# Layer 1's bias in a graph network kernel: written into PSUM by ScalarE instead of multiplied in by TensorE

**Trace summary.** The page is one execution under the profiler, slowest core; times in us unless marked ns, Lnnn a source line. Parts: engine busy times, 40 slices in busy tenths (PEclk is TensorE's granted clock), DMA queues, the critical chain, the costliest instruction groups (busy, mean ns, idle before and its releaser), DMA issues.

```text
span 2779.9 us, 54664 instructions
## 1 busy us (share of the span) xinstructions
PE 2541.3 (91%) x14642; PEld 2100.9 (76%) x14642; DVE 2488.2 (90%) x5422; ACT 1635.6 (59%) x3558; POOL 1832.5 (66%) x1630
## 2 busy tenths in 40 slices
PE   0259999999999999999999999979999999999997
PEld 0048888888888888888888888857777777777775
DVE  4949999999999989999999999979999999999998
ACT  0037777777777767777777777734444444444443
POOL 2866666666666666666666666656666666666664
PEclk9979999999999999999999999989999999999999
DMA  5335555555555664444444444444444444444442
GB/s 89 99 123 171 170 178 171 167 178 171 169 176 175 167 160 173 172 177 171 169 177 173 167 176 176 160 128 146 136 139 136 136 135 135 134 132 129 125 115 60
DMA packets 231130, 419.77 MB, mean 151 GB/s; under 512 B 48596, under 2 KB 153172, under 8 KB 230716
## 3 DMA queue, kind: packets, MB, share of 16 engines
q1 hardware_dynamic: 176300, 315.35, 34.5%
q0 software_dynamic: 51200, 94.10, 13.5%
q10 hardware_dynamic: 3584, 9.83, 1.2%
HBM read 248.41 MB, written 181.85 MB: 155 GB/s over the span
## 4 chain that ended last, share of the span: by engine, by line
PE 59%; issue 20%; DVE 12%; DMA 4%; POOL 3%; DVEq 1%; ACT 1%; SPq 0%; POOLq 0%; ACTq 0%
PE psum L1032 19%; PE psum L1017 19%; PE psum L1003 6%; PE psum L1026 3%; PE psum L1014 3%; PE psum L1043 3%; PE psum L1054 3%; DVE st_e L969 3%; POOL onehot L454 2%; DMA trow<-typ_slots 2%; DVE work L879 2%; DMA out_y<-work 1%; DVE work L898 1%; DVE work L962 1%; DVE mv_e L978 1%
## 5 line engine op out<-in xcount | busy, mean ns | idle before, releaser
L482 POOL TENSOR_TENSOR xt_lo<-work,xt_hi 128x512 fp32r<-128x512 f32 x392 | 521.4, 1345 | 382.8 <-ACT xt_hi L570 382.8
L892 DVE SCALAR_TENSOR_TENSOR work<-work,psum 128x1024 f32<-128x1024 f32 x400 | 485.3, 1213 | 10.9 <-issue 10.8
L898 DVE TENSOR_REDUCE work<-work 128x256 f32<-128x1024 f32 x400 | 486.4, 1216 | 7.0
L1032 PE MATMUL psum<-root_hi,ht_lo 128*128 128x256 f32 x1568 | 442.3, 282 | 0.0
L1032 PE MATMUL psum<-root_lo,ht_hi 128*128 128x256 f32 x1568 | 441.5, 282 | 0.0
L1032 PE MATMUL psum<-root_hi,ht_hi 128*128 128x256 f32 x1568 | 439.7, 280 | 0.0
L580 ACT ACTIVATE work<-work,nb_d,rs_d 128x256 f32<-128x256 f32 (+1 forms) x784 | 407.6, 591 | 32.2 <-DVE nb_d L871 32.0
L558 ACT ACTIVATE ht_hi<-psum 128x512 fp32r<-128x512 f32 x392 | 233.9, 597 | 308.3 <-PE psum L1017 154.3
L1136 PE MATMUL psum<-root_sb,work 128*128 128x256 f32 x1600 | 380.4, 381 | 0.8 <-ACT work L650 0.8
L831 DVE SCALAR_TENSOR_TENSOR ht_lo<-psum,ht_hi 128x512 fp32r<-128x512 f32 x392 | 268.8, 686 | 85.6 <-ACT ht_hi L558 85.5
L469 POOL DMA_INDIRECT work<-agg,slot_ix x200 | 204.3, 1021 | 194.6 <-DVE work L943 185.9
(11 more groups left out here) (123 smaller groups left out, 5488.5 us busy)
## 6 DMA issues: line engine op xcount, KB each, us to landing
work<-in_x SPq DMA_DIRECT2D x195, 512.0 KB, 4.9
out_y<-work SPq DMA_DIRECT2D x195, 512.0 KB, 3.6
src_rows<-work SPq DMA_DIRECT2D x200, 128.0 KB, 3.0
agg<-work SPq DMA_DIRECT2D x200, 128.0 KB, 3.2
work<-src_rows SPq DMA_DIRECT2D x200, 128.0 KB, 2.1
work<-agg SPq DMA_DIRECT2D x200, 128.0 KB, 2.0
trow<-typ_slots ACTq DMA_DIRECT2D x31, 240.0 KB, 2.9
work<-in_x,src_sb POOLq DMA_INDIRECT x200, 3.1
```

The costliest lines, as they stand in the source:

```text
L482: nc.gpsimd.tensor_tensor(xt_lo[:, b, k, 0:4 * m], xt[:, k, 0:4 * m], xt_hi[:, b, k, 0:4 * m].bitcast(F32), ALU.subtract).then_inc(xt_spli ...
L892: nc.vector.scalar_tensor_tensor(out_ap, four, scalar, w_ap, op, ALU.mult).then_inc(e.prod, 1)
L898: nc.vector.tensor_reduce(msg[:, b, :].rearrange("p (b o) -> p o b", o=4), prod[:, b, :].rearrange("p (o b i) -> p o b i", o=4, i=4), AX.X ...
L1032: last = nc.tensor.matmul(psum[0:m, ZB, a * D:(a + 1) * D], part[:, j, t * m:(t + 1) * m], root[:, j, :], start=False, stop=(a == 1 and j ...
```

**Timings so far.**

| what | value |
|---|---|
| median of three runs | 2791.34 us |
| profiled execution: time, span | 2781.68 us, 2779.9 us |
| busy share of the span: TensorE, VectorE, ScalarE, GpSimd | 91%, 90%, 59%, 66% |
| stretch 400 to 800 us (dense stage): TensorE busy | 400.00 us |
| the same stretch: VectorE, ScalarE, GpSimd busy | 373.74, 299.43, 275.14 us |
| the same stretch: granted TensorE clock | 1.00 |
| stretch 1800 to 2780 us (second stage): TensorE, VectorE, ScalarE busy | 899.37, 876.86, 422.73 us |

**Task.**

```python
def rgcn_layer(x, src, dst, edge_type, W, root, bias):
    N, d = x.shape                                  # 100000, 256
    xj = x[src]
    out0 = x @ root + bias
    def body(out, inputs):
        r, Wr = inputs
        mask = (edge_type == r).astype(x.dtype)
        s = segment_sum(xj * mask[:, None], dst, num_segments=N)
        cnt = segment_sum(mask, dst, num_segments=N)
        h = s / jnp.maximum(cnt, 1.0)[:, None]
        hb = h.reshape(N, 64, 4)
        return (out + jnp.einsum('nbi,bio->nbo', hb, Wr).reshape(N, d), None)
    ...
h = relu(rgcn_layer(x, src, dst, edge_type, W1, root1, bias1))
y = layernorm(x + rgcn_layer(h, src, dst, edge_type, W2, root2, bias2))
```

**Patch.** ScalarE writes the bias of layer 1 into the two PSUM banks ahead of `layer1` (`seed`: a copy of a tile of ones, scaled by one bias value for each partition), once for each group and half. TensorE's product of ones with the bias is left out there and its six other products accumulate on what the bank holds; only group 0 still has the product. `layer1` waits for the seed where it waited for `low_h`, and the seed waits for `low_h`. In ScalarE's step the first `xt_copy` moves behind `deviation`. Two small loads bring the bias as columns. Layer 2's bias is as it was.

```diff
+        b1_cols = sb("b1_cols", [P, 2])
...
+        seeded = sem("seeded")
...
-        LD_CONST = 12 * 16
+        LD_CONST = 14 * 16
...
+            for j in range(2):
+                sp.dma_start(b1_cols[:, j:j + 1],
+                             b2[0:1, j * P:(j + 1) * P].rearrange("o k -> k o")).then_inc(ld_const, 16)
...
+            def seed(g, j, m=P):
+
+                act.wait_ge(h_split, g.times(2, j - 1))
+                nc.scalar.activation(psum[:, HT[j], 0:4 * m], ones_r[:, 0:4 * m].bitcast(F32), ACT.Copy,
+                                     scale=b1_cols[:, j:j + 1]).then_inc(seeded, 1)
...
             def step(n):
-                g1, g3 = n.plus(1), n.plus(3)
+                g1, g2, g3 = n.plus(1), n.plus(2), n.plus(3)
                 if not past(g1):
                     relu(g1, 0, size(g1))
                 carry_rows(n)
                 if not past(g1):
                     relu(g1, 1, size(g1))
+                if not past(g2):
+                    seed(g2, 0, size(g2))
                 aggregate_copy(n)
-                if not past(g3):
-                    xt_copy(g3, 0, size(g3))
+                if not past(g2):
+                    seed(g2, 1, size(g2))
                 if not past(n):
                     deviation(n, size(n))
                 if not past(g3):
+                    xt_copy(g3, 0, size(g3))
                     xt_copy(g3, 1, size(g3))
                 if not past(n):
                     normalise(n, size(n))
...
             xt_copy(Idx(2), 1)
+            seed(Idx(1), 0)
+            seed(Idx(1), 1)
             phase_a(step)(act)
...
                 pe.wait_ge(xt_split, g.times(2, 2))
+                cols = slice(j * P, (j + 1) * P)
                 if g.at > 0:
-                    pe.wait_ge(h_split, g.times(2, -1 + j))
-                cols = slice(j * P, (j + 1) * P)
-                nc.tensor.matmul(psum[:, HT[j], 0:4 * m], b1_rows[:, cols], ones_r[:, 0:4 * m], start=True, stop=False)
+                    pe.wait_ge(seeded, g.times(2, -1 + j))
+                else:
+                    nc.tensor.matmul(psum[:, HT[j], 0:4 * m], b1_rows[:, cols], ones_r[:, 0:4 * m], start=True,
+                                     stop=False)
                 for k in range(2):
                     for root, part in ((root1_lo, xt_hi), (root1_hi, xt_lo), (root1_hi, xt_hi)):
                         last = nc.tensor.matmul(psum[:, HT[j], 0:4 * m], root[:, k, cols], part[:, b, k, 0:4 * m],
-                                                start=False, stop=(k == 1 and part is xt_hi and root is root1_hi))
+                                                start=False, stop=(k == 1 and part is xt_hi and root is root1_hi),
+                                                skip_group_check=(g.i is not None or g.at > 0))
                 last.then_inc(h_done, 1)
```

**Estimate beforehand.** TensorE paces the dense stage at 8.39 us a step; a ScalarE and VectorE loop of 8.1 us lets 0.29 of 0.46 us be kept: 195 x 0.29 = 56, rounded to 50 us, giving 2741 us (2702 to 2785).

**Outcome.** The kernel now needs 3.8% less time.

The kernel took 2688.11 us, the median of four runs (2685.69 to 2690.3), against 2791.94 us before (median of four): a ratio of 0.9617, 95% interval 0.96 to 0.9634, 104 us less. The profiled execution took 2690.3 us with a span of 2688.5 us. The dense stage, from the first start of `normalise` to its last, shrank from 1632.7 us (193.4 to 1826.1) to 1533.5 us (201.2 to 1734.7). That is 99 us less over 195 steps: a step went from 8.36 to 7.86 us (each length less 1.6 us for the last group's own `normalise`, divided by 195). The spans differ by 91.4 us only, because the stage began 7.8 us later in the profiled execution after.

What follows compares the result with a forecast made beforehand.

Steps and rivals of the forecast that it cites:

- What TensorE saves: Dense stage: dropping two bias products of 0.23 us saves 0.46 us a step, some 90 us if TensorE alone counted.
- From 0.46 us only 0.29 us are kept: Dense stage: a ScalarE and VectorE loop of 8.1 us limits the step's saving to 0.29 us, 56 us over 195 steps.
- a loop through ScalarE and VectorE of 8.1 us: Dense step: from second-half low_h through deviation, copies, normalise, relu, first-half low_h and statistics to the next second-half low_h, 8.1 us.
- The wait up to the deviation: Loop's first term: the deviation still starts about 1.80 us after low_h of the second half.
- The four copies: Loop term: four copies between the deviation and normalise take 2.05 us.
- normalise until the start of the relu: Loop term: normalise takes 2.08 us before the relu of 0.60 us.
- `low_h` with its statistics: Loop's last term: low_h and statistics take 1.33 us to the next low_h of the second half.
- VectorE's idle allows about as much: Support for the 0.29 us kept: VectorE's idle of 39.5 us in 143 steps allows about that saving.
- The way to the other side: Seeds' waits for low_h delay the deviation another 0.4 us; ScalarE's loop exceeds 8.39 us, about 2810 us; slower: chance 0.08.

**Why the prediction was wrong.**

The forecast was 2741 us, 2702 to 2785 us; the kernel took 2688.1 us. The direction was right, the gain was 104 us instead of 50 us, and the time lies below the range.

**Main cause of the measured outcome.** TensorE paced the dense stage before and paces it after: from 400 to 1600 us it is busy 1195.4 of 1200 us before and 1188.0 us after. Two products of ones a step, 0.23 us each, are gone, and ScalarE writes the bias in time that it would otherwise wait. With the products and the new order on ScalarE the kernel took 2781.3 us; with the new order and no bias at all 2695.2 us: 86 us, or 0.44 us in each of 195 steps. The change itself, with the seeds, took 2688.1 us, so nothing of the saving is given back. The new order on ScalarE is a condition: with the seeds and the old order the kernel took 2831.8 us.

**What TensorE saves: right, a little too small.** The 0.46 us a step, at most 90 us, came out as 0.50 us (8.36 to 7.86 us). The order alone, with the products still there, gives 8 us; without the products 86 us more go, and with the seeds another 7 us, for which the last section has a lead but no proof.

**"From 0.46 us only 0.29 us are kept": this step failed.** It rested on a loop through ScalarE and VectorE of 8.1 us, from `low_h` of the second half by way of the deviation, copies, normalise, relu and back. (The terms that it lists up to the first `low_h` add up to 6.73 us, not to its 6.76 us, which changes little.) The loop is there, but the trace after closes it in 7.78 us (806.03 to 813.81 us, from start to start), and the medians of its pieces over the 152 steps of 400 to 1600 us add up to 7.77 us. The wait up to the deviation was right (1.79 us for 1.80 us). The four copies took 1.90 us instead of 2.05 us, normalise until the start of the relu 1.99 us instead of 2.08 us, and `low_h` with its statistics 1.27 us instead of 1.33 us. The terms were added from single durations and starts with gaps; with no gaps between them, the instructions overlap at their ends: the four of normalise last 2.10 us, but the next start follows 1.99 us after theirs. At 7.78 us the loop stays under the mean step of 7.86 us, if by less than 0.1 us, and a kernel with neither products nor seeds but with the same order is no faster (2695.2 us). So the whole saving is kept, not 0.29 us of it.

**"VectorE's idle allows about as much": the support failed too.** VectorE idled 39.5 us in 143 steps, 0.28 us each, and its work was taken as fixed. It was not: `nb_d`, a 128x4 instruction, took 842 ns because it was held until the first of GpSimd's two `low_x` ended. The new order puts both copies, and with them `low_x`, behind it, and it takes 163 ns. The check would have been right for the old order: without bias and with the old order the kernel took 2721.1 us, with no idle time left on VectorE ahead of `low_h`. With `nb_d` made by four instructions of one column each, which aren't held, and nothing else changed, it took 2699.8 us.

**The way to the other side was real, and the diff avoids it.** The prediction named a deviation 0.4 us later, through the seeds' waits for `low_h`, and 2810 us. In the changed kernel those waits came to 0.4 us in the whole run. But with the seeds and the first copy put back ahead of the deviation it came 0.5 us later, and the kernel took 2831.8 us. The moved copy is thus worth 144 us to the seeds: 70 us go when `nb_d` is made in the form that isn't held (2761.7 us); how the other 74 us divide between the late deviation and that form's own 0.50 us stays open. Without the seeds and with the products still there, the same move was worth 8 us.

**What to carry to other kernels.**

Taking work off the pacing engine pays only as far as the next engine has room, and its room has to be read with its own held instructions in mind: a tiny instruction with a long duration can be a wait, and a row of another engine that ends with it in every step points to the holder, which a run with another form of the instruction then tests. When work is moved onto an in-order engine, put it where that engine waits anyway, and move what has slack behind the instruction for which others wait; here the same two writes cost 43 us against the kernel before while the first copy stood ahead of the deviation, and made it 104 us faster with the copy behind it. Bounds on a loop are better taken from start to start in a stretch without gaps than from a sum of durations.

**What the runs showed of the hardware.**

A VectorE instruction that reads two SBUF tensors (`nb_d`, 128x4) waits while a GpSimd instruction that reads SBUF runs: 842 ns when started inside `low_x`, 163 ns when started ahead of it, and in all 143 steps of 400 to 1600 us before its end follows that of the first `low_x` by 0.014 to 0.025 us. Four instructions with one SBUF tensor and a scalar column each took 0.50 us together inside `low_x`. The Trainium skill, page "SBUF — State Buffer", section "Who interferes with whom", says that a VectorE instruction with two SBUF inputs contends with a GpSimd instruction that reads SBUF, and that the order of issue decides which of the two blocks. The trace agrees: 842 ns behind the start of `low_x` against 163 ns ahead of it.

A ScalarE write of 128x512 from SBUF into PSUM with a scale for each partition took 690 ns, where the relu of that size from PSUM into SBUF took 597 ns.

TensorE's products of layer 2 came closer together in the changed kernel. The mean duration of one group of them in the page after, in the kernel without bias but with the new order (400 to 1600 us), and in the page before:

```profile
L1051 PE MATMUL psum<-root_hi,ht_lo 128*128 128x256 f32 x1568 | 435.9, 278 | 0.0
```

```profile
L1030 PE MATMUL psum<-root_hi,ht_lo 128*128 128x256 f32 x1211 | 341.3, 282 | 0.0
```

```profile
L1032 PE MATMUL psum<-root_hi,ht_lo 128*128 128x256 f32 x1568 | 442.3, 282 | 0.0
```

These durations have modelled ends, but the starts agree: the times from the start of each of the 24 to the start of TensorE's next product add up to 2.79 us a step in the kernel after, 2.87 us in the one without bias and 2.86 us before (400 to 1600 us). The 0.08 us a step would cover the 7 us by which the changed kernel beats the one without any bias. Why they are closer was not tried and stays open.
